# Two-layer graph network on eight cores: native pairs, epilogue places and a table load in one schedule

### What does this kernel compute?

```python
h = relu(layernorm(x))                                  # x: 4096 x 128, adj: 4096 x 4096, float32
x = x + (1 / (adj.sum(1) + beta))[:, None] * (adj @ h + beta[:, None] * h) @ kernel + bias
h = relu(layernorm(x))
m = h @ W_msg + b_msg
p = sigmoid((m @ W_q) @ (m @ W_k).T / sqrt(128) + gate_bias)
a = (p * adj * adj) @ m
u = relu(concatenate([h, a], 1) @ W_upd + b_upd)
x = x + layernorm(u) * gamma + beta_ln
```

### What was edited?

The number of native pairs in block 1 goes from 8 to 10, and they are now 0 to 7, 14 and 15. Each epilogue place now has two values, one for block 0 and one for the later blocks. For block 0 every place of the epilogue lies within block 1. For the later blocks ScalarE copies the sums after pair 4 (before: 3), and the message after pairs 2 and 3 of the block behind the next one (before: 0 and 2); VectorE's low part of the message goes from 17 to 18. The gated layer's steps for its first tile lose their one pair of delay. ScalarE runs one Sigmoid on an unused tile at the start.

```diff
-NATIVE[1] = (0, 1, 2, 3, 6, 9, 14, 15)
+NATIVE[1] = (0, 1, 2, 3, 4, 5, 6, 7, 14, 15)
-LO_ON_VECTOR = (5, 10)
+LO_ON_VECTOR = (9, 12)
-PE_G, ACT_G_HI, DVE_G_LO = 7, 10, 12
+PE_G, ACT_G_HI, DVE_G_LO = 4, 5, 6
-(PE_PROJECT, PE_TURN, PE_MESSAGE, PE_MSG_TURN, PE_OWN, PE_QUERY) = 1, 9, 11, 13, 12, 17
-(ACT_SUMS, ACT_DEG, ACT_RELU, ACT_TURNED, ACT_MSG, ACT_MSG_OUT, ACT_OWN, ACT_Q_HI) = 3, 0, 11, 14, 16, 18, 19, 21
-(DVE_DEG, DVE_RESIDUAL, DVE_MSGT_LO, DVE_Q_LO) = 1, 5, 17, 20
+class Place:
+    def __init__(self, first, later):
+        self.first, self.later = first, later
+    def of(self, e):
+        return self.first if e == 0 else self.later
+PE_PROJECT, PE_TURN, PE_MESSAGE, PE_MSG_TURN = Place(1, 1), Place(5, 9), Place(7, 11), Place(9, 13)
+ACT_DEG, ACT_SUMS, ACT_RELU, ACT_TURNED = Place(0, 0), Place(1, 4), Place(6, 11), Place(7, 14)
+ACT_MSG, ACT_MSG_OUT = Place(9, 18), Place(11, 19)
+DVE_RESIDUAL, DVE_MSGT_LO = Place(3, 5), Place(10, 18)
+DVE_DEG = 1
+PE_OWN, ACT_OWN = 6, 10
+PE_QUERY, ACT_Q_HI, DVE_Q_LO = 11, 13, 13
...
-FIRST_LATER = 1
...
-            if x is not None and k == min(places[pr] + (FIRST_LATER if x == 0 else 0), UNITS - 1)]
+            if x is not None and k == places[pr]]
...
             act.wait_ge(cols_landed, 16)
+            act.activation(unused[:, :], cols_sb[:, 0:1], ACT.Sigmoid)
             act.wait_ge(ident_ready, 1)
```

More of the change, by code:

```diff
@@ L158, in gnn_kernel @@
         ones = sb("ones", [P, 1])
+        unused = sb("unused", [P, 1])
         minus_half = sb("minus_half", [P, max(GROUP_SIZE)])
@@ L536, in epilogue @@
             def epilogue(e, k):
-                if k == PE_PROJECT:
+                if k == PE_PROJECT.of(e):
                     project(e)
-                if k == PE_TURN:
+                if k == PE_TURN.of(e):
                     turn(e)
-                if k == PE_MESSAGE:
+                if k == PE_MESSAGE.of(e):
                     message(e)
-                if k == PE_MSG_TURN:
+                if k == PE_MSG_TURN.of(e):
                     message_turn(e)
@@ L707, in epilogue @@
             def epilogue(e, k):
-                if k == ACT_DEG:
+                if k == ACT_DEG.of(e):
                     copy_degrees(e)
-                if k == ACT_SUMS:
+                if k == ACT_SUMS.of(e):
                     copy_sums(e)
-                if k == ACT_RELU:
+                if k == ACT_RELU.of(e):
                     relu(e)
-                if k == ACT_TURNED:
+                if k == ACT_TURNED.of(e):
                     turned(e)
-                if k == ACT_MSG:
+                if k == ACT_MSG.of(e):
                     message_copy(e)
-                if k == ACT_MSG_OUT:
+                if k == ACT_MSG_OUT.of(e):
                     message_out(e)
@@ L895, in epilogue @@
             def epilogue(e, k):
-                if k == DVE_RESIDUAL:
+                if k == DVE_RESIDUAL.of(e):
                     residual(e)
-                if k == DVE_MSGT_LO:
+                if k == DVE_MSGT_LO.of(e):
                     message_t_lo(e)
```

### Where does the old version spend its time?

How to read it: one execution, slowest core, us unless ns; L and a number is a source line. 1 busy time by engine, 2 the same in 40 slices (tenths; PEclk the granted TensorE clock), 3 DMA queues, 4 the chain that set the end, 5 groups by cost and what they waited for, 6 DMA issues and landing times.

```text
span 316.9 us, 3725 instructions; the slowest of 8 cores (311.5 to 316.9 us)
## 1 busy us (share of the span) xinstructions
PE 290.2 (92%) x1185; PEld 200.6 (63%) x1185; DVE 249.8 (79%) x373; ACT 194.6 (61%) x288; POOL 243.1 (77%) x166
## 2 busy tenths in 40 slices
PE   7699889769997899999998999999999999999991
PEld 6343345537685657886686658765786668866551
DVE  1486964897989986998878986999699877994734
ACT  4355531563869564796449755896479645974631
POOL 2565860797899999997999979997999999960302
PEclk9979999979999999999999999999999999999997
DMA  7999999878599746999399929997599929950000
GB/s 166 265 394 228 343 299 352 291 265 278 190 333 382 255 157 181 300 351 363 66 274 345 388 122 228 331 349 289 161 304 369 344 75 292 337 241 0 2 0 33
DMA packets 13411, 78.76 MB, mean 249 GB/s; under 512 B 1616, under 2 KB 2256, under 8 KB 4944
## 3 DMA queue, kind: packets, MB, share of 16 engines
q1 hardware_dynamic: 11520, 72.23, 67.5%
q10 hardware_dynamic: 1872, 6.31, 7.1%
HBM read 78.27 MB, written 0.26 MB: 248 GB/s over the span
## 4 chain that ended last, share of the span: by engine, by line
PE 50%; DMA 17%; POOL 17%; DVE 7%; ACT 3%; SPq 2%; issue 2%; POOLq 0%; DVEq 0%; ACTq 0%
POOL tile_lo L1018 13%; DMA adj<-in_adj_t 10%; PE agg_ps L392 8%; PE gate_agg_ps L496 8%; PE agg_ps L388 7%; PE agg_ps L389 7%; DMA x<-in_x 7%; PE agg_ps L405 6%; DVE deg_ps L829 3%; ACT tile_hi L629 2%; DVE tile_lo L840 2%; PE scr L451 2%; PE logit_ps L388 2%; PE logit_ps L392 1%; PE logit_ps L389 1%
## 5 line engine op out<-in xcount | busy, mean ns | idle before, releaser
L1018 POOL TENSOR_TENSOR tile_lo<-adj,tile_hi 128x1024 fp32r<-128x1024 f32 x72 | 186.4, 2618 | 23.5 <-ACT tile_hi L629 23.3
L829 DVE TENSOR_TENSOR deg_ps<-deg_ps,adj 128x1024 f32<-128x1024 f32 x112 | 137.4, 1227 | 10.5 <-DMA adj<-in_adj_t 6.0
L629 ACT ACTIVATE tile_hi<-adj 128x1024 fp32r<-128x1024 f32 x92 | 95.5, 1054 | 43.4 <-DMA adj<-in_adj_t 22.9
L392 PE MATMUL agg_ps<-tile_lo,h_hi 128*128 128x512 f32 x184 | 73.4, 399 | 8.9 <-POOL tile_lo L1018 8.9
L388 PE MATMUL agg_ps<-tile_hi,h_hi 128*128 128x512 f32 x184 | 77.1, 419 | 0.7 <-ACT tile_hi L629 0.7
L405 PE MATMUL agg_ps<-adj,msg 128*128 128x512 f32 x144 | 67.7, 613 | 5.2 <-DMA adj<-in_adj_t 5.2
L389 PE MATMUL agg_ps<-tile_hi,h_lo 128*128 128x512 f32 x184 | 72.0, 391 | 0.0
L405 PEld LDWEIGHTS agg_ps<-adj,msg 128*128 128x128 f32 x144 | 27.4, 197 | 36.6 <-issue 28.3
L392 PEld LDWEIGHTS agg_ps<-tile_lo,h_hi 128*128 128x128 f32 x184 | 34.7, 189 | 19.9 <-POOL tile_lo L1018 12.8
L840 DVE TENSOR_TENSOR tile_lo<-adj,tile_hi 128x1024 fp32r<-128x1024 f32 x20 | 40.1, 2005 | 2.2 <-ACT tile_hi L629 2.1
L388 PEld LDWEIGHTS agg_ps<-tile_hi,h_hi 128*128 128x128 f32 x184 | 34.8, 189 | 9.6 <-issue 3.7
(11 more groups left out here) (114 smaller groups left out, 350.3 us busy)
## 6 DMA issues: line engine op xcount, KB each, us to landing
adj<-in_adj_t SPq DMA_DIRECT2D x66, 1024.0 KB, 10.9
gate_adj<-in_adj_t ACTq DMA_DIRECT2D x12, 512.0 KB, 10.2
x<-in_x SPq DMA_DIRECT2D x8, 256.0 KB, 14.0
w_sb<-in_weights SPq DMA_DIRECT2D x1, 320.0 KB, 16.1
out<-node_a SPq DMA_DIRECT2D x2, 128.0 KB, 1.7
rows_sb<-in_rows SPq DMA_DIRECT2D x1, 192.5 KB, 12.5
rows_sb<-in_rows SPq DMA_DIRECT2D x1, 64.0 KB, 16.6
w_sb<-in_weights SPq DMA_DIRECT2D x1, 64.0 KB, 15.5
```

Of the source, the lines that this page charges most:

```text
L392: return pe.matmul(dst, w_hi, m_lo, start=False, stop=stop)
L629: act.activation(tile_hi[:, tile_slot(unit), :, :], adj_unit(b, k), ACT.Copy).then_inc(hi_ready, 1)
L829: dve.tensor_tensor(deg_ps[:, :, :], deg_ps[:, :, :], here, ALU.add).then_inc(deg_added, 1)
L1018: pool.tensor_tensor(tile_lo[:, s, :, :], adj_unit(b, k), tile_hi[:, s, :, :].bitcast(F32), ALU.subtract).then_inc(lo_pool_ready, 1)
```

### How long did it take before?

| | |
|---|---|
| time, median of 3 runs | 318.97 us (318.88 to 319.89) |
| profiled execution: its own time | 318.75 us |
| its span, slowest core (all cores) | 316.9 us (311.5 to 316.9) |
| busy: TensorE, VectorE, GpSimd, ScalarE | 290.2, 249.8, 243.1, 194.6 us |
| granted clock of TensorE, 60 to 70 us | 0.84 |
| granted clock of TensorE, 70 to 295 us | 0.99 to 1.00 |
| DMA share, 30 to 60 us; 145 to 250 us | 1.00; 0.82 to 0.83 |

### Faster or slower?

The changed kernel takes 332.0 us (median of 4 runs, 329.15 to 333.46) beside 318.93 us before: a ratio of 1.04, 95% interval 1.036 to 1.044. It is 13 us slower.

A forecast was written before the change was run, and what follows sets the result against it. Arriving tiles bound the kernel up to about 70 us, then a TensorE hardly ever idle; 9 us lost over blocks 2 to 6 against 3 us gained made it net 6 us slower, 325 us, range 318.5 to 331.

The forecast's parts named there:

- the message copy falls behind the copy of the degrees, so TensorE waits 2.3 us: From block 2 on, ScalarE's message copy moves behind the copy of the degrees; TensorE waits 2.3 us for it.
- 9 us over blocks 2 to 6: Total loss from TensorE's message waits: the wait in four blocks, smaller ones in the others, 9 us over blocks 2 to 6.
- net 6 us slower; if the clock drops after such stalls, it gets worse: Whole kernel: 6 us slower at 325 us, slower given 0.75; a clock drop after stalls would worsen it, no size given.
- the early part gives 3 us, not 8.9: Blocks 1 and 2: fewer split pairs and block 0's earlier epilogue gain 3 us of 8.9 us of low-part waits.
- The reason given: Block 2's low parts on GpSimd start only after ScalarE's copy of the degrees, which waits for VectorE's little-advanced last sum.
- the table load on ScalarE is worth nothing: At the start, the table load is on ScalarE alone and gives no gain.
- The strongest way to the other side: VectorE's sums finish 2 us earlier per block, stalls vanish, early part gives 5 us: 314 us; faster given 0.17.

### Why the prediction had the right side and half the size

**Main cause.** The later message copy is the whole loss. ScalarE now copies the message for TensorE behind the copy of the degrees, which waits for VectorE's last sum, and TensorE stops for it in blocks 3 to 6. With the message's three places (ScalarE's two steps and VectorE's low part) put back alone, the changed kernel took 316.3 us instead of 332.0. The same places moved alone in the kernel before, where they move for block 0 too, gave 338.0 us instead of 318.3. The 15.7 us are two terms of the same four stops: 9.3 us in which TensorE stands still, and 4 x (7.34 - 5.59) = 7.0 us in which the work behind each stop runs at a lower granted clock (0.77 on average from the turn of the message to the next block). The sum of 16.3 is close to the 15.7 measured, or 15.0 with each of the two kernels taken against its own runs of the kernel before.

**Step "the message copy falls behind the copy of the degrees, so TensorE waits 2.3 us": held.** The profile after shows four waits of 2.3 us, and the order on ScalarE that was worked out from the rows of before. With the copy of the degrees moved behind the message copy, and the two high parts and VectorE's part of the message left where the change put them, the waits shrank to 1.0 us and the time to 316.6 us. So it was VectorE's late sum that did it, through ScalarE's fixed order.

**Step "9 us over blocks 2 to 6": right in sum, a little off in its parts.** The forecast had the full wait in the four blocks in which ScalarE waited for VectorE's sums, and smaller ones in the others. 9.3 us were measured, 2.3 in each of blocks 3 to 6. Block 2 has none. Block 6 has the full 2.3, though in the kernel before its wait for the sums was only 0.32 us.

**Step "net 6 us slower; if the clock drops after such stalls, it gets worse": this failed.** The clock was named and priced at nothing. It fell behind 29 of the 32 waits on the eight cores, and on the slowest core behind all four, at 1.75 us each: a term of 7.0 us. Added to the forecast's own 9 us of loss less 3 of gain, it gives the 13 us measured. With the wait filled with throw-away products the kernel took 324.9 us instead of 332.0: TensorE was held up as long as before, and only the idleness was gone. So the idle time itself is what costs those 6 to 7 us. The low clock between 60 and 70 us of the kernel before stood behind a wait of 2.84 us, and the products' rows there gave a price:

```profile
66.82 0.79 PE L392 MATMUL agg_ps<-tile_lo,h_hi 128*128 128x512 f32 x1 [2.84 <-POOL tile_lo L1018]
...
68.70 2.65 PE L405 MATMUL agg_ps<-adj,msg 128*128 128x512 f32 x4
71.18 0.60 PE L446 MATMUL agg_ps<-ident,node_a 128*128 128x128 f32 x4
```

From 66.82 to 71.18 us four split products and four native ones take 4.36 us. At the full clock the starts of such rows are 0.34 us apart for the first product behind a wait, 0.23 for the next three, and 1.72 for the native group, 2.75 in all. So some 1.6 us went there, by this estimate, at a granted clock of 0.61. It is one case only, but the term belonged in the likeliest sum. The Trainium skill, "TensorE: Matmul & The Clock Gate", section "HAM oscillation — how this bites in real kernels", describes a loop that pays for the lowered clock again in every round; this trace agrees, with one slow stretch of 7.3 us in each of blocks 3 to 6 on the slowest core.

**Step "the early part gives 3 us, not 8.9": right in kind, its size perhaps too high.** The early part is the ten native pairs of block 1 with block 0's epilogue among them. With the message places put back, everything else in the change gave 1.9 us (316.33 beside 318.25, interval 1.1 to 3.3). On the slowest cores block 2 does begin 2.5 us earlier (80.5 beside 83.0), but its low parts on GpSimd do not (80.67 beside 80.54). TensorE's waits for low parts fall from 4.5 to 1.8 us in block 1 and rise from 3.2 to 5.4 in block 2, and by block 3 the lead is 0.3 us. The reason given, that block 2's low parts stand behind the copy of the degrees, held: with that copy moved behind the message copy they began 4.35 us ahead of block 2's first product, and the block took 37.2 us in place of 40.2. One reading in it was wrong. In the kernel before, that copy did not wait for VectorE at this place. It followed the message copy, which had waited 4.27 us for TensorE, and started at 78.92 us; after the change it waits 3.01 us for VectorE and starts at 79.04. That it came no earlier was thus luck in part. Which of the other parts brings the 1.9 us was not tried one by one. That the table load on ScalarE is worth nothing was not tried by itself either.

The strongest way to the other side, VectorE's sums coming 2 us earlier, did not happen: in block 3 ScalarE still waited 1.18 us for them, and the copy of the degrees started 26.4 us behind the block's first product in both kernels.

### What carries over to other kernels?

Before an operation is moved later in an engine's list, read what the operations that it now stands behind wait for: here copies that take 1.2 us themselves brought four stops of 2.3 us, because a wait for a third engine lay between their old place and the new one. Price a new stop of the matrix engine at its length plus what the profile shows of the clock behind stops of that length; here that added 1.75 us to 2.3. To tell the two terms apart, fill the stop with throw-away products: what the time then gives back is the clock's share.

### What did the runs show of the hardware?

A stop of 2.3 us in otherwise dense work was enough for TensorE's granted clock to fall: behind 29 of 32 such stops (2.30 to 2.36 us) the next 7.24 to 7.35 us ran at 0.77 on average, where the same work takes 5.59 us at 1.00. Behind the other three it stayed at 1.00. With the message places moved alone in the kernel before, stops of 2.32 or 2.33 us in block 3 left the clock up on 6 of the 8 cores. In blocks 4 to 6 of that kernel stops of 2.93 and 3.12 us left it at 1.00 as well, while behind seven stops of 2.97 to 3.42 us the same work took 8.4 to 8.5 us at 0.66 or 0.67. So the length of a stop alone does not decide it; what does was not settled here.
